# The layout of the input x in device memory: one row per partition, or one block per load

**Profile.** How to read it: one execution, slowest core, us unless ns; L and a number is a source line. 1 busy time by engine, 2 the same in 40 slices (tenths; PEclk the granted TensorE clock), 3 DMA queues, 4 the chain that set the end, 5 groups by cost and what they waited for, 6 DMA issues and landing times.

```text
span 129.6 us, 3001 instructions; the slowest of 8 cores (128.1 to 129.6 us)
## 1 busy us (share of the span) xinstructions
PE 122.1 (94%) x1151; PEld 61.3 (47%) x1151; DVE 103.2 (80%) x154; ACT 94.8 (73%) x185; POOL 68.3 (53%) x106
## 2 busy tenths in 40 slices
PE   5978999989989999999999999999999999999991
PEld 1326859547656756333323333333433233347990
DVE  5068979699999899999999899889979982255272
ACT  4016885874647755999999999999899999991000
POOL 8300319899199588788789168059949411000000
PEclk9999999999999999999999999999999999999999
DMA  3899996740008998001001001012010010013002
GB/s 61 164 386 344 296 331 238 253 93 21 3 8 263 228 206 347 17 0 46 0 0 40 5 0 40 0 46 80 1 46 2 0 40 5 0 47 98 13 9 81
DMA packets 9741, 12.49 MB, mean 96 GB/s; under 512 B 1136, under 2 KB 7040, under 8 KB 9472
## 3 DMA queue, kind: packets, MB, share of 16 engines
q1 hardware_dynamic: 9584, 12.24, 31.5%
q10 hardware_dynamic: 144, 0.07, 0.3%
HBM read 9.41 MB, written 2.89 MB: 95 GB/s over the span
## 4 chain that ended last, share of the span: by engine, by line
PE 73%; DVE 14%; DMA 5%; ACT 4%; issue 1%; ACTq 1%; DVEq 0%
PE psum L949 23%; PE psum L922 14%; DVE unit_max L724 12%; PE psum L896 10%; PE psum L972 6%; PE psum L934 5%; DMA res<-x 5%; PE psum L821 3%; PE psum L849 2%; ACT probs L577 2%; PE psum L906 2%; PE psum L786 2%; PE psum L808 1%; PE psum L796 1%; PE psum L840 1%
## 5 line engine op out<-in xcount | busy, mean ns | idle before, releaser
L724 DVE TENSOR_REDUCE unit_max<-psum 128x2 f32<-128x1024 f32 (+1 forms) x74 | 75.3, 1073 | 4.6 <-PE psum L896 3.9
L577 ACT ACTIVATE probs<-psum 128x512 f32<-128x512 f32 (+1 forms) x119 | 65.6, 643 | 2.3 <-PE psum L922 2.1
L949 PE MATMUL psum<-probs,v_aug 128*32 128x256 f32 x512 | 37.2, 388 | 0.1
L896 PE MATMUL psum<-k_stack,q_stack 51*128 51x512 bf16 x128 | 25.2, 380 | 0.6 <-ACT gu L544 0.6
L922 PE MATMUL psum<-q_stack,k_stack 51*128 51x512 bf16 x128 | 24.6, 384 | 0.5 <-DVE unit_max L724 0.4
L949 PEld LDWEIGHTS psum<-probs,v_aug 128*32 128x32 f32 x512 | 11.9, 108 | 17.2 <-ACT probs L577 6.5
L922 PEld LDWEIGHTS psum<-q_stack,k_stack 51*128 51x128 bf16 x128 | 6.4, 93 | 19.3 <-ACT probs L577 8.5
L896 PEld LDWEIGHTS psum<-k_stack,q_stack 51*128 51x128 bf16 x128 | 7.8, 93 | 9.9 <-issue 3.4
L417 POOL CAST neg_parts<-neg_max 128x8 bf16<-128x8 f32 x8 | 1.7, 218 | 20.2 <-DVE neg_max L731 20.2
L543 ACT ACTIVATE gate<-psum 128x256 f32<-128x256 f32 x10 | 3.8, 383 | 9.4 <-PE psum L934 8.1
L934 PE MATMUL psum<-x_high,w_gu_high 128*128 128x256 f32 x32 | 9.7, 304 | 0.7 <-ACT gu L544 0.6
(11 more groups left out here) (105 smaller groups left out, 153.5 us busy)
## 6 DMA issues: line engine op xcount, KB each, us to landing
gu<-wgu SPq DMA_DIRECT2D x10, 256.0 KB, 9.1
w_dn<-wdn SPq DMA_DIRECT2D x1, 1280.0 KB, 8.7
res<-x SPq DMA_DIRECT2D x4, 256.0 KB, 6.7
xn<-weights_by_expert SPq DMA_DIRECT2D x1, 1024.0 KB, 5.6
heads_out<-heads SPq DMA_DIRECT2D x8, 128.0 KB, 1.7
q_stack<-q_stacks SPq DMA_DIRECT2D x6, 96.0 KB, 4.1
k_stack<-k_stacks SPq DMA_DIRECT2D x12, 48.0 KB, 3.9
spread_all<-spread SPq DMA_DIRECT2D x1, 384.5 KB, 8.0
```

The costliest lines, as they stand in the source:

```text
L577: act.activation(probs[:, i % PSLOTS, part * BLK:(part + n) * BLK], psum[:, bank:bank + n, :].rearrange("p b n -> p (b n)"), ACT.Exp, scal ...
L724: nc.vector.tensor_reduce(unit_max[:, g % 2, a * OT + qt, part:part + n, kh], psum[:, bank:bank + n, :], AX.X, ALU.max).then_inc(max_done, 1)
L896: last = nc.tensor.matmul(pb((PLACE["max", m] + e) % RING), q_stack[rows, p, t, a, qt * P:(qt + 1) * P], k_stack[rows, p, kh * BLK:(kh + 1 ...
L949: last = nc.tensor.matmul(pb(COLLECT)[h * VW:(h + 1) * VW, 0:OWN], v_aug[:, v // 2 * 2 + e, kt, :], probs[:, i % PSLOTS, h * OWN:(h + 1) * ...
```

**Old kernel.**

- time, median of 3 runs: 131.82 us (130.69 to 132.95)
- the profiled execution's own time: 131.51 us
- its span, slowest of 8 cores: 129.6 us (cores 128.1 to 129.6)
- busy share of the span: TensorE, VectorE, ScalarE, GpSimd: 94%, 80%, 73%, 53%
- granted TensorE clock: 1.0 of full speed on nearly all cores (0.999 on one)
- chain of waits: TensorE, VectorE, DMA, ScalarE: 73%, 14%, 5%, 4%
- DMA traffic of the core: 9,741 packets, 12.49 MB, mean 96 GB/s
- the four loads of x, issue to landing: 6.3, 6.7, 6.9 us (least, median, most)

**Reference program.**

```python
def reference(x, ...):                      # x: (2, 1024, 256) f32
    xn = layernorm(x)                       # over the last axis, eps 1e-5
    Q, K, V = xn @ Wq.T, xn @ Wk.T, xn @ Wv.T     # 32 heads of 8, 8 KV heads
    Q, K = rope(Q), rope(K)
    probs = softmax(Q @ K.T / sqrt(8))
    attn = (probs @ V) @ Wo.T
    ffn = silu(xn @ shared_gate) * (xn @ shared_up) @ shared_down
    ffn += sum over the top 2 of 8 experts of p_e * (silu(xn @ w_gate[e]) * (xn @ w_up[e])) @ w_down[e]
    return x + attn + ffn
```

**Modification.** The host lays x out as (4, 128, 2, 256) instead of (128, 8, 256): first the chunk, then the partition, then the two tiles of the chunk. A load then reads one piece of 256 KB, where it read 128 pieces of 2 KB that lie 8 KB apart. The destination in SBUF, the order of the loads and everything behind them are the same.

```diff
         @block.sync
         def _(sp):
             for c in range(CHUNKS):
-                sp.dma_start(res[:, c * CT:(c + 1) * CT, :], x[:, c * CT:(c + 1) * CT, :]).then_inc(x_in[c], 16)
+                sp.dma_start(res[:, c * CT:(c + 1) * CT, :], x[c]).then_inc(x_in[c], 16)
...
-        x_rows = xs[b][tokens].reshape(NT, P, E).transpose(1, 0, 2)
+        x_rows = xs[b][tokens].reshape(CHUNKS, CT, P, E).transpose(0, 2, 1, 3)
```

**Forecast.** The prediction took the kernel, where the change acts, to be bound by the load of x's first chunk. From 131.82 us it took off 0.3 us, a quarter of a 1.2 us bound, giving 131.5 us, range 130.2 to 132.8 us.

**After the run.** Faster: a run takes 1.6% less time than it did.

The changed kernel takes 129.6 us, against 131.9 us for the kernel before in the same comparison: a ratio of 0.984, with a 95% interval of 0.981 to 0.987. That is 1.6% faster, a small gain that is clearly more than its measurement is uncertain. Its times lie within 129.45 to 129.82 us, where those of before spread over 130.69 to 132.95 us. (One run in which one half of the chip ran at a lower clock is left out.) In the profiled executions the slowest core's span went from 129.6 to 127.7 us.

What follows compares the result with a forecast made beforehand.

Steps and rivals of the forecast that it cites:

- The kernel waits for the first chunk of x there: Start of VectorE's statistics: bound by the load of x's first chunk, idle 3.99 us before it, 6.29 us from issue.
- The pieces moved stay the same, and only a slow wide stride can make a gain: Loads of x: still 128 pieces of 2 KB each, no byte or issue removed; gain only if the stride slowed early reads.
- At most 1.2 us can come, and a quarter of it, 0.3 us, is likely: First chunk's 256 KB: 1.9 us at 137 GB/s against 0.7 us at 390 GB/s; a quarter of the bound put down.
- The low rate is mostly a ramp at the start: Transfers between 5 and 6 us: engines busy 0.62 at 137 GB/s, so much of it looked like a ramp that stays.
- The other three chunks are off the path: Later loads of x: the last lands near 8.8 us, VectorE comes to them at 9.71 us without having waited.
- The gain passes undiminished to the end: First stage to kernel end: the 0.3 us carries through if nothing else in that stage ends later, giving 131.5 us.
- In one block the reads might meet in the same part of the memory and cost 1.2 us: First chunk's load: adjacent addresses make the 16 DMA engines meet in memory, 1.2 us more, 133.0 us; no separate chance given.

**Why the prediction was wrong.**

The measured cause: with rows 8 KB apart, the 2 KB packets that the kernel reads first are slow (the first 256 took 207 ns in the mean, against 125 ns with x in blocks). On the slowest core the first statistics could start only at 7.04 us, with x in blocks at 4.97 us at the latest, and this passed to the end as 1.9 us of span. That it is the distance of the rows, and not the lack of one piece, is shown by one run: rows padded to 10 KB, with everything else as before, took 129.7 us, like the change with its 129.6 us. With only the first chunk in one piece and the others in rows of 6 KB it took 129.75 us. Loads measured alone behind the end of the kernel gave the same order (4.5 us of waiting for rows of 8 KB, 3.8 us for blocks, 3.9 us for rows of 10 KB), on the first pass over the memory as on the second.

The prediction was 131.5 us, no measurable change, and the time came out at 129.6 us, below its range. Point by point:

- **The kernel waits for the first chunk of x there.** Right: VectorE stood idle for 3.99 us before it on the slowest core, and this wait is 1.06 us on core 6 of the changed kernel, one of its two slowest.
- **The pieces moved stay the same, and only a slow wide stride can make a gain.** Right: 9,741 packets in both, and the stride was slow. Yet this way was given only 0.3 us.
- **At most 1.2 us can come, and a quarter of it, 0.3 us, is likely.** This is the step that failed. The first statistics of the slowest core came 2.07 us earlier. The bound was worked out from the rate between 5 and 6 us (137 GB/s, against 390 GB/s later), and charged the first chunk only its own 256 KB. Both were wrong. A larger loss lay earlier, between 3 and 4 us, where 121 GB/s became 351 GB/s on the same core. And the first chunk did not come first: when VectorE could start on it at 7.04 us, 390 packets of 2 KB had landed on this core, the worth of three loads of x. After the change 250 had at 4.60 us, the worth of two. A chunk has landed only when its last packet has, and a mean rate doesn't show the longest ones: of the first 128 packets of each core the longest took 0.9 to 1.9 us before and 0.2 to 0.8 us after. (The records don't say to which load a packet belongs, so that these packets held up the first chunk is likely, not shown.)
- **The low rate is mostly a ramp at the start.** Wrong. The engines were busy 0.93 of the time between 3 and 4 us at 121 GB/s. Busy engines at a low rate mean slow packets; a ramp would show idle ones. Even the share of 0.62 between 5 and 6 us, which was taken for a ramp, would have moved some 240 GB/s with packets as quick as those between 7 and 8 us (390 GB/s at 1.01), and moved 137: an estimate from these rows.
- **The other three chunks are off the path.** Right on the core that the prediction read, not on all: on cores 1, 2 and 5 of the kernel before VectorE waited 1.14, 0.18 and 0.31 us for them.
- **The gain passes undiminished to the end.** Nearly: 2.07 us at the first statistics, 1.92 us at the turning of the other chunks, 1.9 us in the span. After the change the start is held by something else. On core 6 the warm-up matmuls end at 8.62 us, on core 4 a later chunk was waited for 0.43 us, and the core with the latest first chunk is no longer the slowest. So an even earlier x would probably bring little; no run tried it.
- **In one block the reads might meet in the same part of the memory and cost 1.2 us.** Wrong: it was the rows of before that were slow. That their reads meet in one part of the memory is not shown.

The Trainium skill bears on this in "DMA: Bandwidth & Descriptors", section "Latency and other measured facts": rows a large power of two apart slow DMA copies, and a few KiB of padding in the row restores the rate; it calls the mechanism, streams that run in step and meet in one channel, an inference. Its figures are 207 GB/s for rows 512 KiB apart and 103 GB/s for 4 MiB. The runs here agree in kind, with 2 KB of padding that brought 2.1 us, and show the effect at 8 KB already. They can't show which part of the memory is met in.

What stays open: why the same rows cost more at the start than at the end. The 2.07 us are those of the slowest core. In the mean of the cores the first statistics moved from 5.85 to 4.25 us, and the longest of the four loads from 7.05 to 5.95 us after its issue, 1.1 us where four loads alone at the end lost 0.7 us. At the start the cores set out together, and the identity matrix is loaded at the same time in packets of 512 B; neither was taken away by itself. Open too is which distance counts most in rows of 8 KB. With 2 KB of padding after every 8 rows (neighbours still 8 KB apart) the kernel took 131.15 us, and with 8 pieces together but their groups 64 KB apart 130.25 us: neither brought the whole gain.

**What to carry to other kernels.**

When the first thing a kernel waits for is a load, look at the time of its packets and at the busy share beside the rate: busy DMA engines that move little are slow packets, and no ramp. Rows 8 KB apart are then suspect (rows 6 and 10 KB apart cost nothing here), and some padding tells it from everything else in one run; a new layout is not needed for that. Read such a wait on every core, since chance spreads it (4.11 to 7.04 us here) and the slowest core is timed.

**What was unexpected of the hardware.**

- With pieces 8 KB apart in blocks of their own (the kernel that took 133.9 us), the cores fell into two sets. The first statistics started at 7.97, 8.04, 8.09 and 8.12 us on cores 0, 2, 4 and 7, and at 5.80, 5.60, 5.43 and 5.76 us on cores 1, 3, 5 and 6: one slow core in each of the pairs 0/1, 2/3, 4/5 and 6/7. Which one it is changes: by the spans (over 130 us, the partner under 129), the slow cores of the next execution were 1, 3, 4 and 7, and in four executions no pair had two and one pair once had none. The Trainium skill says in "HBM Reference", opening section, that one high-bandwidth memory is shared by a pair of cores. The two sets would fit that if the pairs are the neighbours by number; no run tested it.
- In that kernel only the first 128 packets were slow (378 to 433 ns in the mean on the four slow cores). The 384 behind them on these cores, with the same step, took 84 to 95 ns in the mean of each 128. Loads alone at the end, with a step of 8 KB, also lost only 0.7 us. The step alone is not enough; something at the beginning has to come with it.
- In that kernel an idle stretch of 3.46 us on TensorE (core 4) was followed by a granted clock of 0.50 for some 3 us, one of 2.68 us (core 7) by no lower clock. So a late load can cost more than its own lateness: the next stage began 1.4 us later on core 4. This may also explain why the kernel before scatters. Of 22 of its executions, 6 took 132.6 us or more, and each of these had one core with a mean granted clock of 0.986 or 0.987, as core 4 here (0.986). In the other 16 no core was below 0.996, nor in any of the 20 executions of the four layouts that took 130.5 us or less. No trace of those 6 was kept, so that a late load was the reason in them is likely, not shown.
